# Four buffers for transposed blocks, a neighbour block ahead of a wait, and an earlier copy of the neighbour result in a fused two-layer graph network

### What does this kernel compute?

```python
h = jnp.maximum(_layernorm(x), 0.0)
# first layer, X = h, S = adj
S = S + jnp.eye(n)
Rf = S / jnp.clip(S.sum(axis=1, keepdims=True), 1e-12)
Rb = S / jnp.clip(S.sum(axis=0), 1e-12)[:, None]
Xf, Xb, Xa = X, X, X
for s in range(2):
    # logits = Q W2 K^T of Xa; per row the largest entries are kept
    # until 0.9 of the softmax is reached; softmax again over those
    A = _adj_from_feats(Xa, W1, W2, W3)
    Xf = Rf @ Xf
    Xb = Rb @ Xb
    Xa = A @ Xa
    Z = Z + (Xf @ U1[s] + Xb @ U2[s] + Xa @ U3[s])
x = x + layernorm(X + Z) * gamma + beta
# second layer: attention and graph convolution over adj, gated; x = x + sigmoid(...)
```

### What was edited?

The buffers `tr` for transposed chunks become four instead of two, and the chunks of a tile go through them in turn; ScalarE's wait before it overwrites one becomes two chunks looser (`tr_used` against g - 1, before g + 1). In step 0 one block of the neighbour product runs ahead of TensorE's wait for all copied logits (`AHEAD`); in step 1 none. On ScalarE, the copies at the start of an iteration come in another order: the neighbour result (`out_of_s`) before the last chunk, and the second four logits in one go behind both. The scratch space of the program's dynamic DMAs is set to 1024 bytes. The calls that only pass the buffer on are cut here.

```diff
+AHEAD = (1, 0)
+SCRATCH = 1024
...
-        tr = [sb(f"tr{i}", [P, 4 * P]) for i in range(2)]
+        tr = [sb(f"tr{i}", [P, 4 * P]) for i in range(4)]
...
+        def tr_of(step, par, c):
+
+            return tr[c % 4 if step == 0 else (2 * par + c) % 4]
...
-            def use_chunk(g, par, products):
+            def use_chunk(g, t, products):
 
                 pe.wait_ge(tr_ready, g + 3)
                 for o, b, other, start, stop in products:
-                    last = mm(o, tr[par][:, b * P:(b + 1) * P], other, start=start, stop=stop)
+                    last = mm(o, t[:, b * P:(b + 1) * P], other, start=start, stop=stop)
                 last.then_inc(tr_used, 1)
...
                 pe.wait_ge(tr_ready, g + 2)
                 transpose_a(0)
+                some(between, AHEAD[step])
                 pe.wait_ge(l_copied, logits_out)
                 for c in range(1, 5):
                     transpose_a(c)
...
-            def copy_chunk(g, par, width, bank=None):
+            def copy_chunk(g, t, width, bank):
                 act.wait_ge(tr_done, g + 1)
-                act.wait_ge(tr_used, g + 1)
-                copy(tr[par][:, 0:width], (bank or bank_t[par])[:, 0:width]).then_inc(tr_ready, 1)
+                act.wait_ge(tr_used, g - 1)
+                copy(t[:, 0:width], bank[:, 0:width]).then_inc(tr_ready, 1)
...
                     if real(k + 1) and not first(k):
                         copy_logits(step, k + 1, 1 - par, range(4))
-                    if real(k - 2):
-                        copy_last_chunk(step, k - 2)
-                    if real(k + 1) and not first(k):
-                        copy_logits(step, k + 1, 1 - par, range(4, 6))
                     if real(k - 1):
                         out_of_s(step, k - 1)
+                    if real(k - 2):
+                        copy_last_chunk(step, k - 2, par)
                     if real(k + 1) and not first(k):
-                        copy_logits(step, k + 1, 1 - par, range(6, NL))
+                        copy_logits(step, k + 1, 1 - par, range(4, NL))
                     for part in itertools.islice(product, 2):
                         part()
...
-    nc = bacc.Bacc("TRN2", target_bir_lowering=False, num_devices=1)
+    nc = bacc.Bacc("TRN2", target_bir_lowering=False, num_devices=1, dynamic_dma_scratch_size=SCRATCH)
```

More of the change, by code:

```diff
@@ L482, in two_blocks, with project_kq @@
                 return rows[:, 0:P], rows[:, P:2 * P]
-            def project_kq(g, par, m, odd):
+            def project_kq(g, t, m, odd):
                 pe.wait_ge(tr_ready, g + 3)
@@ L489, in project_kq @@
                     cols = c * QK + odd * DA
-                    last = mm(bank_m[:, 0:P], wqk[:, cols:cols + P], tr[par][:, c * P:(c + 1) * P],
+                    last = mm(bank_m[:, 0:P], wqk[:, cols:cols + P], t[:, c * P:(c + 1) * P],
                               start=(c == 0), stop=(c == 1))
@@ L499, in first_kq @@
                 if ends:
-                    project_kq(k - 1, 1 - par, k - 1, 1 - par)
+                    project_kq(k - 1, tr[1 - par], k - 1, 1 - par)
             steps(pe, first_kq)
@@ L532, in some, with a_product @@
                     next(work, None)
-            def a_product(step, k, between, n_between, logits_out, first_logits):
+            def a_product(step, k, par, between, n_between, logits_out, first_logits):
                 n = step * NT + k
@@ L543, in product @@
                         pe.wait_ge(xa_ready, 1 + n)
-                    use_chunk(g + c, c % 2, [(bank_xa[:, 0:D], j % 4, src[:, j * W:j * W + D],
+                    use_chunk(g + c, tr_of(step, par, c), [(bank_xa[:, 0:D], j % 4, src[:, j * W:j * W + D],
                                               j == 0, j == NT - 1) for j in range(4 * c, min(4 * c + 4, NT))])
@@ L578, in a_product @@
                 pe.wait_ge(y_ready, 1 + k)
-                z_product(k, 0)
+                z_product(k, par, 0)
                 some(between, n_between[AC])
@@ L582, in a_product, with z_product @@
                 transpose_chunk(g + 9, 1, four_blocks(2))
-                z_product(k, 1)
+                z_product(k, par, 1)
                 first_logits()
-            def z_product(k, c):
-                use_chunk(chunk_of(1, k) + 7 + c, (7 + c) % 2,
+            def z_product(k, par, c):
+                use_chunk(chunk_of(1, k) + 7 + c, tr_of(1, par, 7 + c),
                           [(bank_m[:, 0:D], b, u_sb[:, (4 * c + b) * D:(4 * c + b + 1) * D],
@@ L602, in iteration @@
                         if step == 0:
-                            project_kq(chunk_of(0, k - 2) + 7, 1, NT + k - 2, par)
+                            project_kq(chunk_of(0, k - 2) + 7, tr_of(0, par, 7), NT + k - 2, par)
                         else:
-                            z_product(k - 2, 2)
+                            z_product(k - 2, par, 2)
                     if real(k - 1):
-                        a_product(step, k - 1, between, FILL[step],
+                        a_product(step, k - 1, 1 - par, between, FILL[step],
                                   NL * (step * NT + (k + 2 if real(k + 1) else NT)), first_logits)
@@ L804, in out_of_s, with copy_last_chunk @@
                          inv_sums[:, bass.ds(2 * k + 1, 1)]).then_inc(s_ready, 1)
-            def copy_last_chunk(step, k):
+            def copy_last_chunk(step, k, par):
                 if step == 0:
-                    copy_chunk(chunk_of(0, k) + 7, 1, 2 * P)
+                    copy_chunk(chunk_of(0, k) + 7, tr_of(0, par, 7), 2 * P, bank_t[1])
                 else:
-                    copy_chunk(chunk_of(1, k) + 9, 1, 4 * P, chunk_bank[9])
+                    copy_chunk(chunk_of(1, k) + 9, tr_of(1, par, 9), 4 * P, chunk_bank[9])
             def kq_out(k):
@@ L826, in product_parts @@
                 for c in range(AC):
-                    yield lambda c=c: copy_chunk(g + c, c % 2, P * min(4, NT - 4 * c), chunk_bank[c])
+                    yield lambda c=c: copy_chunk(g + c, tr_of(step, par, c), P * min(4, NT - 4 * c), chunk_bank[c])
                 if step == 1:
-                    yield lambda: copy_chunk(g + 7, 1, 4 * P, chunk_bank[7])
+                    yield lambda: copy_chunk(g + 7, tr_of(1, par, 7), 4 * P, chunk_bank[7])
                 yield lambda: xa_out(step, k, par)
                 if step == 1:
-                    yield lambda: copy_chunk(g + 8, 0, 4 * P, chunk_bank[8])
+                    yield lambda: copy_chunk(g + 8, tr_of(1, par, 8), 4 * P, chunk_bank[8])
             def y_norm(t):
```

### What does the profiler show before the change?

One profiled execution on the slowest core, in us unless ns is written; L12 is line 12 of the kernel. 1 busy time (PEld: TensorE's weight loads), 2 busy tenths in 40 slices (PEclk: granted clock), 3 DMA queues, 4 the chain that ended last, 5 costly groups with the idle time before them and its releaser, 6 DMA issues.

```text
span 2870.2 us, 41212 instructions
## 1 busy us (share of the span) xinstructions
PE 2702.0 (94%) x11968; PEld 1999.1 (70%) x11968; DVE 2186.2 (76%) x5101; ACT 1731.7 (60%) x3180; POOL 122.2 (4%) x170
## 2 busy tenths in 40 slices
PE   6699999999998499999999999999998999999997
PEld 4577777777776266666666666656666888888886
DVE  4677777777776688889888888889883477766773
ACT  4878877877883777777777777777753311111110
POOL 0000000000000001010101000100111000000000
PEclk9899999999999699999999999999999999999999
DMA  1121121111112011111111111111101022222220
GB/s 71 41 68 50 50 75 50 50 62 63 50 51 74 25 37 42 39 42 39 42 39 42 39 42 39 42 41 40 52 29 64 24 77 83 96 77 77 77 79 29
DMA packets 40599, 151.10 MB, mean 53 GB/s; under 512 B 5937, under 2 KB 19696, under 8 KB 40048
## 3 DMA queue, kind: packets, MB, share of 16 engines
q1 hardware_dynamic: 40432, 149.53, 15.1%
HBM read 142.70 MB, written 3.41 MB: 51 GB/s over the span
## 4 chain that ended last, share of the span: by engine, by line
PE 35%; DVE 34%; DVEq 15%; issue 10%; ACT 3%; ACTq 1%; DMA 1%; POOL 0%; SPq 0%; POOLq 0%
PE bank_l L657 10%; PE bank_t L652 10%; DVE cand L1027 6%; DVE a_buf L1018 6%; DVE tops L1262 5%; DVEq L974 5%; PE bank_s L524 5%; DVE a_buf L1094 4%; PE bank_xa L478 4%; DVEq L1229 2%; DVEq L1216 2%; DVE ranked L1034 1%; DVE col_part L1237 1%; DVEq L1239 1%; PE bank_l L512 1%
## 5 line engine op out<-in xcount | busy, mean ns | idle before, releaser
L524 PE MATMUL bank_s<-fb,ring 128*128 128x512 f32 x1352 | 619.2, 594 | 0.0
L524 PEld LDWEIGHTS bank_s<-fb,ring 128*128 128x128 f32 x1352 | 252.2, 189 | 243.8 <-issue 234.3
L478 PE MATMUL bank_xa<-xs,tr 128*128 128x256 f32 x1352 | 325.5, 382 | 10.3 <-ACT tr L670 10.3
L524 PE MATMUL bank_s<-xs,ring 128*128 128x257 f32 x1352 | 326.1, 379 | 0.0
L478 PE MATMUL bank_xa<-xa,tr 128*128 128x256 f32 x1352 | 321.0, 379 | 0.0
L478 PEld LDWEIGHTS bank_xa<-xa,tr 128*128 128x128 f32 x1352 | 251.9, 189 | 86.3 <-issue 59.8
L652 PE MATMUL bank_t<-fb,e 128*128 128x258 f32 x1352 | 299.0, 380 | 1.3 <-ACT fb L670 1.3
L657 PE MATMUL bank_l<-xa,kq 128*128 128x257 f32 x1352 | 297.9, 379 | 2.1 <-DVE kq L1366 2.1
L909 ACT ACTIVATE a_buf<-a_buf 128x3328 f32<-128x3328 f32 x26 | 77.4, 2977 | 356.0 <-DVE a_buf L1359 356.0
L478 PEld LDWEIGHTS bank_xa<-xs,tr 128*128 128x128 f32 x1352 | 247.8, 189 | 59.9 <-ACT tr L670 28.7
L652 PEld LDWEIGHTS bank_t<-fb,e 128*128 128x128 f32 x1352 | 255.8, 189 | 40.2 <-issue 1.5
(11 more groups left out here) (217 smaller groups left out, 3973.3 us busy)
## 6 DMA issues: line engine op xcount, KB each, us to landing
ring<-in_adj_t SPq DMA_DIRECT2D x104, 832.0 KB, 4.5
e<-in_adj_t SPq DMA_DIRECT2D x52, 832.0 KB, 5.8
fb<-in_x SPq DMA_DIRECT2D x2, 1664.0 KB, 8.4
q_st<-kq SPq DMA_DIRECT2D x104, 32.0 KB, 3.1
kq<-in_x SPq DMA_DIRECT2D x26, 128.0 KB, 4.3
out<-stage SPq DMA_DIRECT2D x25, 128.0 KB, 1.7
kq<-in_u_all SPq DMA_DIRECT2D x1, 1536.0 KB, 6.7
ring<-in_rows SPq DMA_DIRECT2D x1, 384.0 KB, 3.6
```

The lines of the kernel that those rows point to most:

```text
L478: last = mm(o, tr[par][:, b * P:(b + 1) * P], other, start=start, stop=stop)
L524: last = mm(bank_s[:, 0:width], ring[:, half, b * P:(b + 1) * P], src[:, j * row:j * row + width], start=(j == 0), stop=(j == NT - 1))
```

### What were the times without the change?

| | |
|---|---|
| time, median of 3 runs | 2871.22 us (2870.72 to 2871.36) |
| the profiled execution: time, span | 2872.1 us, 2870.2 us |
| PE (TensorE matmul) busy | 2702.0 us, 94% |
| DVE (VectorE) busy | 2186.2 us, 76% |
| ACT (ScalarE) busy | 1731.7 us, 60% |
| chain of waits that ended last, by engine | PE 35%, DVE 34%, DVEq 15%, issue 10%, ACT 3% |
| PE busy in 140 to 640 us (step 0) | 484.02 of 500 us |
| PE and DVE busy in 1600 to 1800 us (step 1) | 195.60 and 177.05 of 200 us |

### Did it help?

The kernel needs nearly the same time, 0.42% less.

The changed kernel takes 2860.14 us (median of 5 runs, 2854.61 to 2861.82), the one before 2871.22 us (median of 5, 2868.53 to 2874.86). The ratio is 0.9958, 95% interval 0.9947 to 0.9968: faster by 0.42%, 11 us. In the experiments further down each ratio is to the kernel before as it ran beside them, with a median of 2872.59 us (23 runs) for the first four and 2873.94 us (9 runs) for the last two.

What follows compares the result with a forecast made beforehand. TensorE was taken to set the pace where the change acts, its two step 0 waits giving at most 23.0 us. 12.7 + 5 + 4 = 21.7 us, less 3.7, gives 18 us: 2853 us, range 2840 to 2867.

Steps and rivals of the forecast that it cites:

- The first wait, 12.7 us: Step 0, TensorE's transposes waiting for copied logits, 0.55 us a tile: reordered copy and one block remove all 12.7 us.
- The second wait, half of 10.3 us: Step 0, TensorE's product waiting for a transposed block: earlier logits and freed buffers remove half, 5 us.
- Step 1, 4 us off: Step 1, TensorE's wait for copied logits, some 20 us over the step: a fifth, 4 us, is gained.
- adverse case: Both steps: TensorE stands 0.5 us per tile for the last chunk, second wait grows; near 2884 us, slower given 0.04.
- The 3.7 us taken off for new waits: Whole kernel: 3.7 us deducted from the 21.7 us gain for new waits as the iterations move closer.
- The main term: Step 0, TensorE's wait for the last copied logits: all 12.7 us removed.

Runs made afterwards that it cites:

- the first four: Against the kernel before: ScalarE's order alone (0.9981), one block alone (0.9966), four buffers with smaller scratch alone (0.9999); the changed kernel with two blocks ahead (0.9941).
- the last two: Changed kernel with two buffers and old scratch space (0.9946); changed kernel with old copy order in iterations without logits (0.9942); ratios to the kernel before.
- the six other variants: Order alone, block alone, four buffers alone, two blocks ahead, order and block with two buffers, old order where no logits: 2855.65 to 2871.39 us.

### Why was the prediction right, and which of its terms were not?

**The main cause.** TensorE waited 0.55 us in every tile of step 0, 12.7 us over 23 tiles, for the last copied logits. The change takes this wait away entirely, and the rest of step 0 became 15.9 us shorter (765.2 to 749.2 us). Two parts of the change do it, each shown alone: with ScalarE's new order alone step 0 was 5.7 us shorter (the kernel 2866.29 us, ratio 0.9981), with the one neighbour block ahead of the wait alone 9.2 us (2862.14 us, ratio 0.9966). A tile of step 0 took 31.31 us before, 30.97 us with the order, 30.87 us with the block and 30.53 us with both (means of 22 tiles): the two gains, 0.34 and 0.44 us, add up. The four buffers have no measurable part in it: with the buffers and the smaller scratch space alone the kernel took 2871.39 us (ratio 0.9999, 0.9990 to 1.0008), and with order and block but two buffers and the old scratch space 2856.53 us (ratio 0.9946).

**The first wait, 12.7 us: right.** The prediction was that the neighbour result's copy, taken out from between the last logit copies, and the block in front would together cover all of this wait, and it went. It priced the block at 379 ns, which is one of its two matmul instructions; the block takes 0.44 us. The wait was worth even more than the profile shows as idle. Four transposes in a row hand over after 0.44 us (542.74 to 543.18 us in the trace after). Before, the work behind the four that began at 552.78 us began at 553.93 us, 0.71 us later than it could have, of which 0.55 us are shown as idle; the last transposes' modelled end covers the other 0.16 us. Over 13 tiles the period, from one tile to the next, fell from 31.31 to 30.53 us (143.90 to 550.95 us before, 144.09 to 540.92 us after), 0.79 us a tile. At the end of step 0 some of this is lost again: over 22 tiles 17.3 us were gained (145.18 to 834.05 us before, 145.37 to 816.92 us after), and from there to the first logits of step 1 it took 1.4 us more. The Trainium skill, "TensorE: Matmul & The Clock Gate", section "Step-by-step: what each phase is for", says that a matmul's drain is hidden only behind a matmul that follows at once; that a restart after a wait costs 0.16 us more than the idle time agrees with that.

**The second wait, half of 10.3 us: wrong.** This is TensorE's wait of 0.45 us a tile for the third transposed chunk. The step said that the chunk would come sooner because its sequence starts from earlier logits. It does, but TensorE starts its transposes earlier by as much. Both run from the last logit copy. VectorE's maximum (3.63 us) and a ScalarE pass (3.07 us) lie between it and the chunk's copy, which ends 8.27 us later before and 8.26 us after; TensorE is there some 0.45 us sooner in both, and the wait measured 10.1 us after. Buffers could not shorten it, since the copy of this chunk did not wait for one: with four buffers alone it stayed at 10.3 us. It shrinks when TensorE comes later after the last logit copy: with the block in front and the old order it was 5.5 us, with the new order and two blocks in front 3.6 us.

**Step 1, 4 us off: wrong in sign.** The prediction scaled TensorE's wait for logit copies, 6.1 us in 300 us, to some 20 us over the step and took a fifth of it. From 950 to 2050 us the wait was 13.9 us (beside one of 41.0 us at 990.60 us), and making it shorter brought nothing, because VectorE sets the pace: in 1600 to 1900 us it waited 0.8 us for another engine before and not at all after. Sixteen tiles of the middle of the step, before:

```profile
1227.58 1.23 PE L512 MATMUL bank_l<-kq,q_st 64*128 64x512 f32 x5 [1.69 <-ACT e L670]
...
1983.56 1.23 PE L512 MATMUL bank_l<-kq,q_st 64*128 64x512 f32 x5 [1.46 <-ACT e L670]
```

and after:

```profile
1212.44 1.23 PE L518 MATMUL bank_l<-kq,q_st 64*128 64x512 f32 x5 [0.83 <-ACT e L677]
...
1968.47 1.23 PE L518 MATMUL bank_l<-kq,q_st 64*128 64x512 f32 x5 [1.23 <-ACT e L677]
```

They took 755.98 us before and 756.03 us after. Step 1 as a whole took 4.2 us more. Of this, 1.8 us lie in its main part: 3.4 us were lost at its end, and some 1.5 us gained ahead of it, in its first tiles, which no run here explains. In the last two tiles TensorE has no logits to compute, the neighbour result is copied ahead of the last chunk, and TensorE stands 1.42 us twice for that chunk. With the old order put back in those iterations alone, the end of step 1 (from the second four logits of the last tile that has them) took 106.18 us, as before the change; with the whole change it took 109.54 us. The prediction named this cost as its adverse case, 0.5 us in every tile, and put it near 2884 us; by its own terms 52 tiles come to 26 us, some 2897 us. In tiles with logits the cost is all but hidden (0.24 us in 11 tiles of step 1), because TensorE computes them while the neighbour result is copied.

**The 3.7 us taken off for new waits: near, by luck.** The prediction meant waits that come as the iterations move closer. What came were waits for the last chunk at the ends of both steps: 1.42 us twice in step 1, and 0.81 us twice in step 0, 4.5 us of idle time in all:

```profile
845.82 0.71 PE L496 MATMUL bank_m<-tr,wqk 128*128 128x128 f32 x4 [0.81 <-ACT tr L677]
...
873.19 0.71 PE L496 MATMUL bank_m<-tr,wqk 128*128 128x128 f32 x4 [0.81 <-ACT tr L677]
```

The ends of the two steps took 1.4 and 3.4 us more than before, 4.8 us.

**The other 2.4 us of step 1** lie in its first logits, 20.39 against 17.99 us, and are not shown to be the change's. The same instructions ran at another clock. In 909 to 927 us before, the granted clock was 0.72 of full speed, in 893.3 to 913.7 us after, 0.51; one group of four chunks took 1.23 us there and 2.28 us here:

```profile
913.48 1.23 PE L512 MATMUL bank_l<-kq,q_st 64*128 64x512 f32 x5 [1.17 <-ACT e L670]
```

```profile
897.72 2.28 PE L518 MATMUL bank_l<-kq,q_st 64*128 64x512 f32 x5 [1.16 <-ACT e L677]
```

That is 2.4 GHz in the first and 1.2 GHz in the second (granted clock 1.00 and 0.50), after the same idle times of TensorE, 2.79 us and then 1.17 or 1.16 us. In the profiled executions of the six other variants this stretch took 16.85 to 19.89 us. Part of the spread of the runs, 7 us from 2854.61 to 2861.82 us, may come from such stretches; this was not tested.

**The sum.** 18 us were forecast, 11.1 us measured (12.0 us in the spans of the profiled executions). The main term held and was larger, 17.3 us where 12.7 us were counted; the 5 us of the second wait did not come; step 1 gained some 1.5 us ahead of its end where 4 us were counted; the ends of the two steps lost 4.8 us where 3.7 us were taken off; and the first logits of step 1, which the prediction did not count, took 2.4 us more.

### What carries over to other kernels?

Where two engines hand work to and fro, find the event from which both sides of a wait are counted: work moved into the gap ahead of that event is gain as long as the other engine has room (here one block brought its whole 0.44 us a tile, and a second one 2.9 us in all of step 0 where 10 us were expected), and a later wait that is counted from the same event on both sides does not shrink with it. Waits for a buffer on an engine with time to spare were worth nothing here: add buffers where the trace shows such a wait on the engine that sets the pace. And when an order of copies is chosen for the steady tiles, look at the first and last iterations of the loop, where the work that hid the reordered copy is missing.

### What did the runs show of the hardware?

A wait in a stream of transposes cost 0.71 us where the profile shows 0.55 us of idle time: the modelled end of the last transpose before it covers 0.16 us.

VectorE begins every second tile of the loop of step 0 some 3.3 to 4.3 us late, with no releaser, and the others 0.15 us late (3.77 and 0.15 us at 542.72 and 508.89 us with two blocks ahead); the loop of its program holds two tiles. In the tiles that stand outside the loop it is 0.25 us or less (172.68 and 799.02 us before). So it comes with the loop's turn; no run here shows what fills the time. The Trainium skill, "Runtime: NRT & Kernel Launch", section "Instruction fetch mechanics", says that a taken branch to a page of instructions that is not at hand stalls the engine while it is fetched; the period of two tiles agrees with that. In the changed kernel it is hidden with 0.3 to 0.5 us to spare (so long VectorE's maximum waits for the logits in such a tile), and with two blocks ahead it set the pace in 7 of 9 such tiles.
